# FFN gather and attention tail: one-hot rows in two operations, x joined to the output in PSUM, part of the row counts moved to ScalarE, filler counts changed

## The diff under test

In both FFNs the one-hot matrix is written by two VectorE operations of four tiles each, in place of one; the gather goes tile by tile and begins with the first four tiles; the filler matmuls ahead of it go from 20 to 3 in the first FFN and 7 in the second. For the last arrivals, a row's own comparisons with earlier rows are no longer made by VectorE: the Sign and Relu operations of ScalarE give their sums as well (`accum_out`), and one VectorE operation (`fold_ahead`) turns these into counts. At the end of the first attention and of the causal attention ScalarE covers fewer earlier tiles (two and one fewer) and VectorE compares those. In the tail of the causal attention the second half of x is put into the output's PSUM banks by a matmul with the identity; VectorE takes the statistics of two tiles straight from PSUM and ScalarE copies x back to SBUF. `low_values`, four VectorE operations, moves to earlier in the first half and to later in the second. Filler counts at the end of both attentions change. `move_x`, `begin_output` and `fold_ahead` are new and stand in the diff.

```diff
@@ -109,16 +113,22 @@
                 self.nc.gpsimd.memset(self.counts[:, tiles, len(self.arrivals) + n], len(self.arrivals[a]) * P).then_inc(self.counts_cleared, 1)
+            self.nc.gpsimd.memset(self.counts[:, self.span(a), 0], self.reach(a)).then_inc(self.counts_cleared, 1)
+    def reach(self, a):
+        return self.starts[a] - self.left[a] * P
...
-    def statistics(self, dve, a, scraps):
+    def statistics(self, dve, a, scraps, rows=None):
         nc, x, tiles = self.nc, self.m.x, self.arrivals[a]
-        for t in tiles:
-            last = nc.vector.bn_stats(self.stats[:, t, :], x[:, t, 0:D])
+        rows = rows or [x[:, t, 0:D] for t in tiles]
+        for t, row in zip(tiles, rows):
+            last = nc.vector.bn_stats(self.stats[:, t, :], row)
         last.then_inc(self.stats_ready, 1)
@@ -132,7 +142,7 @@
         for i, t in enumerate(tiles):
-            last = nc.vector.scalar_tensor_tensor(scraps[i], x[:, t, 0:D], x[:, t, MEAN:MEAN + 1], self.m.wr[:, :],
+            last = nc.vector.scalar_tensor_tensor(scraps[i], rows[i], x[:, t, MEAN:MEAN + 1], self.m.wr[:, :],
                                                   ALU.subtract, ALU.mult, accum_out=x[:, t, DOT:DOT + 1])
@@ -193,30 +203,47 @@
-        earlier = self.starts[a]
+        reach = self.reach(a)
         act.wait_ge(self.weights_ready, a + 1)
         for i, t in enumerate(self.arrivals[a]):
-            self.nc.scalar.activation(results[i][:, 0:earlier], row[:, 0:earlier], ACT.Sign, bias=self.m.x[:, t, WEIGHT:WEIGHT + 1],
-                                      scale=-1.0).then_inc(self.signs_ready, 1)
+            self.nc.scalar.activation(results[i][:, 0:reach], row[:, 0:reach], ACT.Sign, bias=self.m.x[:, t, WEIGHT:WEIGHT + 1],
+                                      scale=-1.0, accum_out=self.signs[:, t:t + 1]).then_inc(self.signs_ready, 1)
     def less_ahead(self, act, a, results):
-        earlier = self.starts[a]
-        for i in range(len(self.arrivals[a])):
+        reach = self.reach(a)
+        for i, t in enumerate(self.arrivals[a]):
             act.wait_ge(self.signs_ready, self.tiles_ahead(a) + i + 1)
-            self.nc.scalar.activation(results[i][:, 0:earlier], results[i][:, 0:earlier], ACT.Relu, scale=-1.0).then_inc(self.compared_ahead, 1)
+            self.nc.scalar.activation(results[i][:, 0:reach], results[i][:, 0:reach], ACT.Relu, scale=-1.0,
+                                      accum_out=self.lesses[:, t:t + 1]).then_inc(self.compared_ahead, 1)
+    def fold_ahead(self, dve):
+        first, last = self.ahead[0], self.ahead[-1]
+        at = slice(self.arrivals[first][0], self.arrivals[last][-1] + 1, self.span(last).step)
+        dve.wait_ge(self.compared_ahead, self.NAHEAD)
+        dve.wait_ge(self.counts_cleared, self.CLEARS)
+        self.nc.vector.scalar_tensor_tensor(self.counts[:, at, len(self.arrivals)], self.signs[:, at], -1.0, self.lesses[:, at],
+                                            ALU.mult, ALU.subtract).then_inc(self.folded_ahead, 1)
...
         pe.wait_ge(self.compared_ahead, self.tiles_ahead(a) + n_arrived)
-        for n, t in enumerate(sum((list(tiles) for tiles in self.arrivals[:a]), [])):
+        for n, t in enumerate(self.covered(a)):
             for i in range(n_arrived):
...
+    def covered(self, a):
+        return sum((list(tiles) for tiles in self.arrivals[:a]), [])[0:self.reach(a) // P]
     def tiles_before(self, a):
-        return [slice(0, self.arrivals[a][0])] if len(self.arrivals[a]) == 1 else [self.span(b) for b in range(a)]
+        covered = self.covered(a)
+        if len(self.arrivals[a]) == 1:
+            return [slice(0, len(covered))]
+        groups = [[t for t in self.arrivals[b] if t in covered] for b in range(a)]
+        return [slice(g[0], g[-1] + 1, g[1] - g[0] if len(g) > 1 else 1) for g in groups if g]
@@ -229,11 +256,13 @@
         dve.wait_ge(self.counts_cleared, self.CLEARS)
-        for t in sum((list(tiles) for tiles in self.arrivals[a if a in self.ahead else 0:a + 1]), []):
+        older = sum((list(tiles) for tiles in self.arrivals[:a]), [])
+        mine = self.reach(a) if a in self.ahead else 0
+        for t in older[mine // P:] + list(self.arrivals[a]):
             if self.compares >= len(scraps):
                 dve.wait_ge(self.compared, self.compares - len(scraps) + 1)
-            cols = slice(0 if t in self.arrivals[a] else first, last)
+            cols = slice(mine if t in self.arrivals[a] else first, last)
             self.nc.vector.tensor_scalar(scraps[self.compares % len(scraps)][:, cols], row[:, cols],
@@ -319,6 +348,7 @@
 L1_AHEAD = (T - 3, T - 2, T - 1)
+L1_LEFT = {T - 3: 0, T - 2: 0, T - 1: 2}
@@ -338,7 +368,7 @@
 FFN_LOADS_AFTER = 6
-WARM_L1 = (3, 7, 7, 1)
+WARM_L1 = (3, 7, 5, 2)
@@ -1196,7 +1226,7 @@
-WARM_FFN, WARM_BACK, WARM_ADDS = 20, 6, 58
+WARM_FFN, WARM_BACK, WARM_ADDS = {"a": 3, "b": 7}, 6, 58
@@ -1291,6 +1321,8 @@
             dve.wait_ge(router.compared, router.compares)
+            router.fold_ahead(dve)
+            dve.wait_ge(router.folded_ahead, 1)
             dve.wait_ge(router.sums_in, len(router.ahead))
@@ -1302,9 +1334,11 @@
             dve.wait_ge(slot_ready, 1)
-            nc.vector.tensor_tensor(onehot[:, :, :], m.slot_no[:, :].unsqueeze(1).to_broadcast([P, T, CAPACITY]),
-                                    slot[:, :].unsqueeze(2).to_broadcast([P, T, CAPACITY]),
-                                    ALU.is_equal).then_inc(onehot_ready, 1)
+            for first in (0, T // 2):
+                tiles = slice(first, first + T // 2)
+                nc.vector.tensor_tensor(onehot[:, tiles, :], m.slot_no[:, :].unsqueeze(1).to_broadcast([P, T // 2, CAPACITY]),
+                                        slot[:, tiles].unsqueeze(2).to_broadcast([P, T // 2, CAPACITY]),
+                                        ALU.is_equal).then_inc(onehot_ready, 1)
@@ -1333,7 +1367,7 @@
             if beside is not None:
-                pool.wait_ge(onehot_ready, 1)
+                pool.wait_ge(onehot_ready, 2)
                 beside.fill(pool)
@@ -1383,14 +1417,14 @@
             nc.tensor.matmul(ps_blk, m.ones[:, :], m.b2[0:1, 0:CO], start=True, stop=False)
-            keep_warm(WARM_FFN, banks[5])
+            keep_warm(WARM_FFN[tag], banks[5])
             pe.wait_ge(router.normed, len(router.arrivals))
-            pe.wait_ge(onehot_ready, 1)
-            for k in range(DK):
-                for t in range(T):
+            for t in range(T):
+                pe.wait_ge(onehot_ready, 1 + t // (T // 2))
+                for k in range(DK):
                     last = nc.tensor.matmul(ps_xgT[:, k * CAPACITY:(k + 1) * CAPACITY], m.xn[:, t, k * P:(k + 1) * P], onehot[:, t, :],
-                                            start=t == 0, stop=t == T - 1)
+                                            start=t == 0 and k == 0, stop=t == T - 1 and k == DK - 1)
             last.then_inc(gathered, 1)
@@ -1474,7 +1508,7 @@
 WARM_X = {("X", 0, DK - 1): 4}
-WARM_TAIL = {"values": 4, ("Y", 1, 1): 3, ("U", 1, 0): 2, ("O", 1, 1): 14, ("W", 1, 0): 10, ("W", 1, 1): 16, "sums": 2}
+WARM_TAIL = {"values": 1, ("U", 1, 0): 2, ("O", 1, 1): 13, ("W", 1, 0): 8, ("W", 1, 1): 14, "sums": 2}
@@ -1526,6 +1560,7 @@
 ATT_ARRIVALS = [list(range(f * ST + i, f * ST + ST, 2)) for f in range(2) for i in range(2)]
+ATT_LEFT = {len(ATT_ARRIVALS) - 1: 1}
@@ -1814,22 +1850,31 @@
                         rotate(a, b)
-                        if (a, b) == (1, 1):
+                        if (a, b) == (1, 0):
                             low_values(0)
...
                         values(a)
-                        if a == 1:
-                            low_values(1)
                     if kind == "M":
                         maximum(a, b)
+                        if a == 2 and b == len(MAX_PIECES[a]) - 1:
+                            low_values(1)
                     if kind == "Y":
                         normalise(a, b)
-                    if kind == "O":
+                    if kind == "O" and a == 0:
                         add_output(a, b)
...
                         router.statistics(dve, 2 * a + b, dot_scraps)
+                    if kind == "O" and a == 1:
+                        rows = None
+                        if b == 0:
+                            dve.wait_ge(ring_filled, SLOT_NO[(kind, a, b)] + 1)
+                            sums = ps_f[SLOT_NO[(kind, a, b)] % NBANKS]
+                            rows = [sums[:, n * D:(n + 1) * D] for n in range(2)]
+                        else:
+                            dve.wait_ge(x_moved, 1)
+                        router.statistics(dve, 2 * a + b, dot_scraps, rows)
                 if m == COUNTED_AT:
@@ -1876,6 +1921,7 @@
                     router.negate_root(pool, i)
+            pool.wait_ge(x_moved, 1)
             router.normalise(pool, nc.gpsimd, 3)
@@ -1897,6 +1943,11 @@
+            def move_x(slot):
+                act.wait_ge(ring_filled, SLOT_NO[slot] + 1)
```

(32 more changed lines are left out.)

## The computation

```python
x = x + lightning_attn(layernorm(x))        # 16 heads, decay per head, out projection
x = x + ffn(layernorm(x))
x = x + causal_attn(layernorm(x))           # 16 query and 4 key/value heads of 16, out projection + bo
x = x + ffn(layernorm(x))

def ffn(x):                                  # per batch; K = 64 rows
    weights = x @ W_r + b_r                  # one number per row
    topk_vals, topk_idx = top_k(weights, K)
    threshold = topk_vals[-1]
    xg = x[topk_idx]
    blk = gelu(xg @ W1 + b1) @ W2 + b2
    vals = blk * (weights[topk_idx] * (topk_vals > threshold))
    return scatter_add(zeros_like(x), topk_idx, vals) + x * ~(weights > threshold)
```

## The kernel as it stood

| | us |
|---|---|
| time, median of 3 (range) | 383.97 (383.67 to 384.17) |
| the profiled execution's own time | 383.97 |
| its span on the slowest core | 382.2 |
| first attention, last 6 us of it (241 to 247): PE / DVE / ACT busy | 5.40 / 5.28 / 4.83 |
| first FFN to its weighted values (247 to 262): PE / DVE / ACT busy | 14.71 / 6.64 / 5.25 |
| causal attention, first rows and keys (274 to 289): PE / DVE / ACT busy | 14.34 / 9.14 / 6.93 |
| causal attention, pieces (289 to 347.9): PE / DVE / ACT busy | 57.56 / 40.27 / 41.98 |
| tail of the attention (347.9 to 364.1): PE / DVE / ACT busy | 15.61 / 11.65 / 6.88 |
| last FFN and stores (364.1 to 382.2): PE / DVE / ACT busy | 14.90 / 5.38 / 5.65 |

### Profiler output for the unedited kernel

How to read it: one execution, slowest core, us unless ns; L and a number is a source line. 1 busy time by engine, 2 the same in 40 slices (tenths; PEclk the granted TensorE clock), 3 DMA queues, 4 the chain that set the end, 5 groups by cost and what they waited for, 6 DMA issues and landing times.

```text
span 382.2 us, 6499 instructions; the slowest of 8 cores (378.7 to 382.2 us)
## 1 busy us (share of the span) xinstructions
PE 368.6 (96%) x2179; PEld 282.9 (74%) x2179; DVE 268.1 (70%) x653; ACT 221.3 (58%) x486; POOL 200.2 (52%) x204
## 2 busy tenths in 40 slices
PE   7979999999999999999999999999999999999996
PEld 7857877777778878878677677697666777666786
DVE  3784986687778678679677988855756866771942
ACT  1795776466756465756476672732247596781532
POOL 2465576457755465566376775581147575520500
PEclk9987999999999999999999999999999999999999
DMA  7980102006120010000000000082000000000001
GB/s 178 271 254 7 57 0 71 0 8 224 52 68 2 0 55 2 2 2 0 0 2 3 0 2 1 2 235 69 0 0 3 0 3 0 0 2 0 3 0 57
DMA packets 9522, 15.59 MB, mean 41 GB/s; under 512 B 2705, under 2 KB 6418, under 8 KB 9362
## 3 DMA queue, kind: packets, MB, share of 16 engines
q1 hardware_dynamic: 8946, 14.92, 13.4%
q10 hardware_dynamic: 544, 0.26, 0.2%
HBM read 14.65 MB, written 0.52 MB: 40 GB/s over the span
## 4 chain that ended last, share of the span: by engine, by line
PE 81%; DVE 10%; ACT 3%; issue 3%; DMA 1%; POOL 1%; SPq 0%; DVEq 0%; POOLq 0%; ACTq 0%
PE proj L990 15%; PE ps_w L1101 11%; PE ps_o L1062 7%; PE ps_s L1041 7%; PE ps_o L1056 7%; PE ps_y_c L2063 5%; PE ps_u L1075 5%; PE ps_b_c L2040 2%; PE ps_b_c L2070 2%; DVE part_max_c L1758 2%; PE ps_f_c L1978 2%; DVE qT L586 1%; PE ps_f_c L1999 1%; DMA x_sb<-in_x 1%; PE bank_b L1401 1%
## 5 line engine op out<-in xcount | busy, mean ns | idle before, releaser
L915 POOL TENSOR_TENSOR swapped<-swapped,sin_sb 128x512 f32<-128x512 f32 x40 | 53.3, 1334 | 40.3 <-ACT swapped L791 40.2
L939 POOL TENSOR_TENSOR v_dec_lo<-v_dec,v_dec_hi 128x512 fp32r<-128x512 f32 x28 | 36.2, 1294 | 37.6 <-ACT v_dec_hi L826 37.3
L990 PE MATMUL proj<-xnT_hi,wkq_hi 128*128 128x512 f32 x74 | 44.4, 601 | 0.0
L929 POOL TENSOR_TENSOR q_dec<-qT,outer_sb 128x512 f32<-128x512 f32 x28 | 41.0, 1463 | 4.1 <-DVE qT L586 2.5
L790 ACT ACTIVATE swapped<-proj 64x512 f32<-64x512 f32 x37 | 22.0, 596 | 28.8 <-PE proj L990 28.7
L1041 PE MATMUL ps_s<-qT,kT 128*128 128x512 f32 x64 | 34.0, 613 | 2.0 <-DVE qT L586 1.9
L815 ACT ACTIVATE v_dec<-v_rows,vdecay_sb 128x128 f32<-128x128 f32 x112 | 35.7, 390 | 0.3
L1871 POOL TENSOR_TENSOR probs_lo_c<-probs_c,probs_hi_c 128x512 fp32r<-128x512 f32 (+3 forms) x29 | 27.7, 975 | 15.4 <-ACT probs_hi_c L1914 14.9
L835 ACT ACTIVATE oT_hi<-ps_o 128x512 fp32r<-128x512 f32 x28 | 16.7, 595 | 32.6 <-PE ps_o L1062 32.6
L1062 PE MATMUL ps_o<-scores,v_rows 128*128 128x512 f32 x64 | 33.8, 610 | 0.9 <-issue 0.9
L586 DVE TENSOR_TENSOR qT<-qT,swapped 128x512 f32<-128x512 f32 x32 | 32.5, 1034 | 1.4 <-POOL swapped L915 1.4
(11 more groups left out here) (308 smaller groups left out, 963.8 us busy)
## 6 DMA issues: line engine op xcount, KB each, us to landing
raw_wo<-in_wo SPq DMA_DIRECT2D x4, 512.0 KB, 3.9
w<-in_w SPq DMA_DIRECT2D x2, 1024.0 KB
raw_kq<-in_wkq SPq DMA_DIRECT2D x3, 640.0 KB, 4.3
x_sb<-in_x SPq DMA_DIRECT2D x4, 256.0 KB, 6.0
rope_c<-in_a_rope SPq DMA_DIRECT2D x1, 1024.0 KB, 8.2
decay_sb<-in_decay SPq DMA_DIRECT2D x1, 768.0 KB, 11.0
outer_sb<-in_outer SPq DMA_DIRECT2D x1, 768.0 KB, 11.1
sel_in_c<-in_a_sel SPq DMA_DIRECT2D x1, 768.0 KB, 8.4
```

What stands on the lines that cost most here:

```text
L915: nc.gpsimd.tensor_tensor(swapped[:, r % NSWAP, :], swapped[:, r % NSWAP, :], sin[:, f * HALF:(f + 1) * HALF], ALU.mult)\
L929: nc.gpsimd.tensor_tensor(q_dec[:, s % 2, :, :], qT[:, f, :, i * P:(i + 1) * P], outer[:, g * GROUP:(g + 1) * GROUP, :], ALU.mult).then_in ...
L939: nc.gpsimd.tensor_tensor(v_dec_lo[:, n % 2, :], v_dec[:, n % 2, :], v_dec_hi[:, n % 2, :].bitcast(F32), ALU.subtract)\
L990: last = nc.tensor.matmul(dst, lhs(k, a), rhs(k, b), start=i == 0, stop=i == len(PRODUCTS) - 1)
```

## A guess before measuring

The prediction took a chain of short dependent steps, not the sum of PE's work, to set the end where the change acts. Its gains, 1.6 + 1.0 + 0.2 + 0.5 = 3.3 us, gave 380.7 us, range 379.3 to 382.5.

## On the chip

Run time went up by 2.5%.

The changed kernel takes 393.63 us (median; 391.51 to 396.38) against 384.07 us before: a ratio of 1.0251, 95% interval 1.022 to 1.0282. It is slower; 380.7 us was forecast.

The account below looks back on a forecast made before the run.

Parts of the forecast that it names:

- filler only passes time: Whole changed region: a chain of short dependent steps sets the end; filler matmuls pass time, so shortening a step moves all after.
- The other side: ScalarE's sums cost 0.3 us or more each and PE's clock falls through an FFN: about 386 us; slower 0.05.
- Earlier gather: Both FFNs: halved one-hot operation and fewer fillers start the gather earlier, about 0.9 and 0.7 us, 1.6 us; its length stays.
- Tail: End of the causal attention: VectorE's addition of x and its counts leave the path, less costs on PE: 1.0 us.
- The addition of x: Tail: 0.69 us on VectorE leaves the path once per pair of tiles, last weights about 1.4 us earlier.
- the two terms against it: Tail: x in PSUM costs PE four short matmuls, perhaps 0.2 us; leftover fillers hold the last weights' spread about 0.2 us.
- ScalarE's sums: Tail: giving sums costs Sign and Relu 0.1 us each, cancelling about 0.1 us each of four saved by fewer columns.
- VectorE's counts: Tail: VectorE's own counts shrink by over 2 us and fall off the path.
- End of the first attention: End of the first attention: the same trade as in the tail gives 0.2 us.
- Start of the causal attention: Low values, 1.62 us, move into a VectorE gap, freeing the maxima; PE late by only 0.7 us, so 0.5 us taken.
- The sum of the parts: Whole kernel: gathers 1.6, tail 1.0, end of first attention 0.2 and attention start 0.5 us give 3.3 us.

## Review

### Why the prediction was wrong

The main cause: the clock of TensorE. The change cuts the filler matmuls ahead of the gathers of the two FFNs from 20 to 3 and 7. On five cores of the profiled execution in the first FFN and on six in the second, the granted clock then falls from 1.00 to 0.50 at the start of the gather or within 2.4 us of it, and stays there for most of the FFN. On a core that fell in both this costs 6.3 us in the first FFN and 7.9 us in the second. The changed kernel with the 20 fillers put back ahead of both gathers, and nothing else, took 381.59 us in place of 393.63; the kernel before with nothing but that filler cut took 396.75 us in place of 383.92.

- **The step that failed: filler only passes time.** The prediction counted 17 and 13 filler matmuls as pure delay to be taken off. They were also what kept the clock up through the gather and the FFN behind it. The gather's own matmuls fill PE's row in the profile (1.00 of every full microsecond) and the clock falls under them all the same, while with 20 fillers ahead it stays at 1.00 under the same matmuls. What the filler does to keep the clock, its own work or the 0.5 to 0.75 us by which it holds back the gather, was not taken apart. The order of the gather's loops had no part: turned back alone, it left 393.14 us.
- **The other side was named and put too low.** A fall to the lower level through one FFN was named, at 386 us, within a chance of 0.05 for slower as a whole. One FFN cut gives times around that: with only the second one cut four executions took 383.71 to 389.11 us. But both were cut, and the slowest of eight cores sets the time, so a fall on any one core is enough: one fallen core made the kernel with only the second FFN cut, and the tail's filler as before, end at 386.69 us, where an execution that by its clocks had none took 382.12 us. The trace of the kernel before had the clock at 1.00 through both FFNs on all cores, but it did hold a fall and its price, at the start of the first attention: between 26.1 and 32.9 us core 5 had the clock at 0.50, soon after a wait of PE of 1.90 us, and its 128x512 matmuls followed one another every 0.43 us in place of 0.23 us. It reached the first gather at 249.04 us, core 0, with no fall there, at 246.19 us.
- **Earlier gather, 1.6 us forecast.** On a core whose clock stays up the gather starts 0.75 us earlier after the count in the first FFN and 0.53 us in the second, and the first FFN matmul 0.72 and 0.51 us, 1.2 us together. Most of the difference is one reading: the forecast took the end of the fillers (366.59 us) as the gather's old start, which the timeline has at 366.43 us, 0.16 us sooner, in each FFN. The gather's length stayed as forecast, 3.76 us against 3.74. The gain was not to be had with this cut, as it is the cut that drops the clock.
- **Tail, 1.0 us forecast.** Measured 1.53 us (10.30 for 11.71 to the last weights, 4.34 for 4.46 to the count). The addition of x left the path twice as forecast (the second pair's statistics start 1.41 us earlier, counted from the copy of the last sums), and the two terms against it, 0.2 us each, were put too high: with x in PSUM the output matmul starts 0.09 us later, and the eight fillers ahead of the last weights' spread did not hold it back (it starts 0.17 us after the weights are ready, against 0.14 us before). ScalarE's sums cost 0.19 us to read, about 0.09 us of it on the chain, close to the 0.1 us assumed, and cancelled against the shorter operations as forecast. VectorE's counts left the path as forecast, but they shrank by 0.9 us (5.96 to 5.02), not by over 2 us.
- **End of the first attention, 0.2 us forecast:** 0.31 us. **Start of the causal attention, 0.5 us forecast:** 0.48 us over the pieces of the attention.
- **The sum of the parts was right where the clock held:** 3.55 us against 3.3 forecast, summed over the stages of the one core with no fall in either FFN. It is made up of misses on both sides: 0.4 us less than forecast at the gathers, 0.5 us more in the tail and 0.1 us more at the end of the first attention. The core's span fell by 1.9 us only, from 379.4 to 377.5, as an early fall of its clock, which that core did not have in the trace before, came ahead of these stages. Two falls in the FFNs take back 14.3 us on a core that has both.

The Trainium skill, "TensorE: Matmul & The Clock Gate", Part 1, has the clock depend on how busy PE was in the recent past. The runs agree in that the filler ahead of the gather decided: 17 and 13 short matmuls fewer were the difference between 1.00 and 0.50. But PE's share in the profile is no measure of it, as it stood at 1.00 when the clock fell.

### What to carry to other kernels

Before cutting filler, ask what clock the stage behind it will have, and price a fall by that stage's matmuls at half the clock: here 1.2 us to gain against 14.3 us to lose (the slowdown measured was a factor of 1.8, not 2). PE busy at 100% in the profile does not say that the clock will hold. Whether it is the gather's narrow matmuls (64 columns, each with a weight load) that put it at risk was not tried. Look at the granted clock for each stage and each core, since the slowest of all cores sets the time and a rare fall on one is enough. When a change bundles filler cuts with real shortenings, time them apart: the same change with the filler ahead of the gathers left alone was 0.56% faster than before.

### What the runs showed of the hardware beyond that

- **A clock fall in an unbroken run of matmuls.** In the first FFN it came about 1.7 us after the gather's start on core 5 and about 2.4 us after it on core 1, with no wait of PE in between; in the second it came within 0.1 us of the gather's start on cores 2, 3 and 5. The cores of one execution fell or held apart from each other. At the lower level the 32 matmuls of the first FFN product took 6.72 us in place of 3.71, a factor of 1.8 and not 2.
- **The same four VectorE operations at 1.71 us and 0.62 us.** The low values of the attention (128x64 each) took 1.71 us on core 0 while a GpSimd addition of 128x512 tensors (1.33 us) ran beside them, and 0.62 us once moved to where GpSimd was idle. The maxima that run beside the addition now went from 3.26 to 3.43 us. That the neighbour is the cause is read from the two timelines and was not tried by itself.
- **Statistics from PSUM cost as much as from SBUF:** 0.76 us for two tiles against 0.74 us, so reading the joined sum in PSUM was free for VectorE.
